# A graph kernel's first max walk: TensorE picks one row of each 26 from split rows in SBUF, with the products of the same turn laid around the pick

### What is the reference?

```python
def _pool_max(h, edge_src, edge_dst):
    pooled = jax.ops.segment_max(h[edge_src], edge_dst, num_segments=N)
    ...
# three times, with h = the nodes' rows after the step before:
#   update: own rows @ Wm[:, :256].T + pooled @ Wm[:, 256:].T + bm, relu (and a layer norm in steps 2 and 3)
# beside the first one, on x:
#   q, k = elu(x @ wq + bq) + 1, elu(x @ wk + bk) + 1;  v = x @ wv + bv
#   x + (q (k^T v) / (q sum(k) + 1e-6)) @ wo + bo
```

### What was edited?

- Walk 1 gets picks as well: step 25 of each turn, in bank 5 (`ONE_PICK`). Walks 2 and 3 keep their three (`THREE_PICKS`).
- The rows of `h` stay in SBUF from the stage that makes them (`layer.rows`), and are split into three bf16 parts by ScalarE and VectorE at the start of walk 1, behind the first credits to GpSimd, which can so fill the ring meanwhile. The buffer of the remainders is the walk's own `state`. TensorE waits for the whole split.
- The 75 matmuls of a pick are cut into four pieces (7, 6, 6 and 6 tiles), put between the products of the attention and the own product. Banks are dealt out anew to make room: the heads' spread in banks 0 and 1, their transposes in bank 3 alone, the output in bank 4.
- The bias of the own product and of the attention's output is added by one bf16 matmul over three rows (`SplitBias`) instead of a float32 one over one row, in all three walks.
- The node numbers are made once in the setup instead of by GpSimd at the start of walks 2 and 3.
- The own product of walk 1 is written over `layer.rows`. Update 3 runs while the buffers of parts are still held.
- TensorE does the pick of the turn between before it waits for the mixed work's weights and map.

```diff
-PICK_STEPS = (8, 17, 25)
-PICK_BANKS = (0, 1, 6)
+THREE_PICKS = ((8, 17, 25), (0, 1, 6))
+ONE_PICK = ((25,), (5,))
...
+            pool.iota(c.node_no[:, :], pattern=[[P, NT]], base=0, channel_multiplier=1)
...
     def prepare(self, vec):
-        vec.wait_ge(self.numbered, 1)
-        vec.tensor_copy(self.node[:, :], self.node_i[:, :]).then_inc(self.ready, 1)
+        vec.tensor_copy(self.node[:, :], self.c.node_no[:, :]).then_inc(self.ready, 1)
...
+    def all_scalar(self, act):
+        for g in range(G + 1):
+            if g < G:
+                self.high(act, g)
+            if g > 0:
+                self.mid(act, g - 1)
+
+    def all_vector(self, vec):
+        for g in range(G + 1):
+            if g < G:
+                self.rest(vec, g)
+            if g > 0:
+                self.low(vec, g - 1)
+        vec.wait_ge(self.low_ready, G)
...
+        split = None
+        if split_rows is not None:
+            split = SplitRows(c, name, split_rows, parts,
+                              state[:, 0:2 * J, :].rearrange("p (a j) d -> p a j d", a=2))
...
             for n, w in enumerate(work):
+                if n == 1 and which == "tensor":
+                    between(turn, w)
                 w.before(engine, which)
-                if n == 1:
+                if n == 1 and which != "tensor":
                     between(turn, w)
-                    turn += 1
+                turn += n == 1
...
         @block.gpsimd
         def _(pool):
-            if picks:
-                picks.number(pool)
...
+            if split:
+                split.all_vector(vec)
             if picks:
                 picks.prepare(vec)
...
             if picks:
                 picks.open(pe)
+            if split:
+                pe.wait_ge(split.low_ready, G)
...
         @block.scalar
         def _(act):
+            if split:
+                split.all_scalar(act)
...
 class KeyValue1
+    def picking_turn(self, eng, g, pick):
+        def aside(j):
+            if j >= 1:
+                pick(0, 0, *((0, 7), (7, 13), (13, 19), (19, NT))[j - 1])
+        self.turn(eng, "tensor", g, aside)
...
 class Mixed1
+        self.bx = SplitBias(c, sb, "mixed1_bx", c.dram["L1_gnn_bm1"], self.x_step)
+        self.bo = SplitBias(c, sb, "mixed1_bo", c.dram["L1_mix_bo"], self.o_step)
...
+            eng.wait_ge(self.bx.ready, 1)
+            eng.wait_ge(self.bo.ready, 1)
...
         if which == "vector":
+            self.bx.split(eng)
+            self.bo.split(eng)
...
+    def picking_turn(self, eng, g, pick):
+        pieces = {
+            "query 3": ((0, 0, 0, 7),), "own 1": ((0, 0, 7, 13),), "own 3": ((0, 0, 13, 19),),
+            "spread 1": ((0, 0, 19, NT),),
+            "out 0": ((1, 0, 0, 7),), "out 1": ((1, 0, 7, 13),), "out 2": ((1, 0, 13, 19),), "out 3": ((1, 0, 19, NT),),
+        }
+        def aside(place):
+            for piece in pieces.get(place, ()):
+                pick(*piece)
+        self.turn(eng, "tensor", g, aside)
...
-                eng.matmul(out, c.ones[0:1, :], self.bo[:, :], start=False, stop=True).then_inc(self.product, 1)
+                self.bo.add(eng, out).then_inc(self.product, 1)
+                aside(f"out {j}")
...
-def own_product(pe, c, bank, cols, w, b):
+def own_product(pe, bank, cols, w, bias):
     for k in range(KD):
         pe.matmul(bank, cols[k], w[:, k, :], start=(k == 0), stop=False)
-    return pe.matmul(bank, c.ones[0:1, :], b[:, :], start=False, stop=True)
+    return bias.add(pe, bank)
...
         self.rows = sb("rows", [P, NT, D])
-        self.own = sb("own", [P, NT, D])
+        self.own = self.rows
...
+                edge_walk(c, "walk1", d["h"], "max0", (kv, Mixed1(c, kv, layer)), parts=parts, pattern=ONE_PICK,
+                          split_rows=layer.rows)
                 update(c, "update1", layer, d["w_m1_t"], out_rows=d["a1"], parts=parts)
+                layer.own = Local(c, inner, "graph1")("own", [P, NT, D])
```

More of the change, by code:

```diff
@@ L86, in __init__ @@
         self.count_up = self.sb("count_up", [P, P], I32)
+        self.node_no = self.sb("node_no", [P, NT], I32)
         self.keep = self.sb("keep", [P, LANE + TURN])
@@ L616, in __init__ @@
         self.hot = sb("pick_hot", [P, self.K, NT, P], BF16)
[L617 to L621, removed]
+        self.ready, self.diag_ready, self.spread, self.hot_ready, self.picked = c.sems(
+            name, "pick_ready", "diag_ready", "src_spread", "hot_ready", "picked")
     def prepare(self, vec):
-        vec.wait_ge(self.numbered, 1)
-        vec.tensor_copy(self.node[:, :], self.node_i[:, :]).then_inc(self.ready, 1)
+        vec.tensor_copy(self.node[:, :], self.c.node_no[:, :]).then_inc(self.ready, 1)
         by_turn = self.c.src[:, :].rearrange("p (i n) -> p i n", n=TURN)
@@ L689, with __init__ @@
 class SplitRows:
-    def __init__(self, c, sb, name, rows, parts):
-        self.rows, self.parts = rows, parts
-        self.left = sb(f"{name}_left", [P, 2, J, D])
+    def __init__(self, c, name, rows, parts, left):
+        self.rows, self.parts, self.left = rows, parts, left
         self.high_ready, self.left_ready, self.mid_ready, self.low_ready = c.sems(
@@ L720, in low, with edge_walk @@
                           ).then_inc(self.low_ready, 1)
-def edge_walk(c, name, table, reduce, work=None, parts=None):
+def edge_walk(c, name, table, reduce, work=None, parts=None, pattern=None, split_rows=None):
     nc, dram = c.nc, c.dram
@@ L757, in edge_walk @@
         if parts is not None:
-            picks = RowPicks(c, sb, name, parts, PICK_STEPS, [c.bank[b][:, 0:D] for b in PICK_BANKS],
-                             c.bank[7][:, 0:P])
+            steps, banks = pattern
+            picks = RowPicks(c, sb, name, parts, steps, [c.bank[b][:, 0:D] for b in banks], c.bank[7][:, 0:P])
+        split = None
+        if split_rows is not None:
+            split = SplitRows(c, name, split_rows, parts,
+                              state[:, 0:2 * J, :].rearrange("p (a j) d -> p a j d", a=2))
         gathered = [n for n in range(TURN) if not picks or picks.slot(n) is None]
@@ L900, in group @@
                     return
[L901 to L909, removed]
+                w.picking_turn(pe, g, lambda r, s, first=0, end=NT: picks.pick(pe, i + r, s, walked, CREDIT, first, end))
             def between(i, w):
@@ L2053, in add, with finish_layer0 @@
         return pe.matmul(bank, self.ones[:, :], self.parts[:, :], start=False, stop=True)
-def finish_layer0(c, r):
+def finish_layer0(c, r, h):
     own, sb = stage(c, "finish0")
@@ L2071, in finish_layer0 @@
         cols = sb("cols", [P, KD, NP])
-        h = sb("h", [P, NT, D])
         z = share[:, 0, :, :]
@@ L2269, in first, with turn @@
             eng.sem_inc(self.used, J)
-    def turn(self, eng, which, g):
+    def picking_turn(self, eng, g, pick):
[3 more added lines that the diff above has]
+        self.turn(eng, "tensor", g, aside)
+    def turn(self, eng, which, g, aside=None):
         c = self.c
@@ L2275, in turn @@
         if which == "tensor":
+            if aside:
+                aside(-1)
             self.cols.wait(eng, g, 0)
@@ L2288, in turn @@
                     product(j + 1)
+                if aside:
+                    aside(j)
                 eng.wait_ge(self.key_ready, g * J + (j + 1))
@@ L2366, in buffers @@
         self.wo = sb("w_o", [P, KD, D])
-        self.bo = sb("b_o", [1, D])
         self.q = sb("q", [P, KD, GW])
@@ L2377, in buffers @@
             "heads_ready", "flipped", "heads_t_ready", "product", "added", "step")
+        self.x_step, self.o_step = c.sems("mixed1", "x_step", "o_step")
+        self.bx = SplitBias(c, sb, "mixed1_bx", c.dram["L1_gnn_bm1"], self.x_step)
+        self.bo = SplitBias(c, sb, "mixed1_bo", c.dram["L1_mix_bo"], self.o_step)
     def first(self, eng, which):
@@ L2383, in first @@
             eng.dma_start(self.wo[:, :, :], chunked(d["L1_mix_wo"])).then_inc(self.w_in, 16)
-            eng.dma_start(self.bo[:, :], one_row(d["L1_mix_bo"])).then_inc(self.w_in, 16)
             eng.dma_start(self.wx[:, :, :], chunked(d["w_m1_t"])[:, 0:KD, :]).then_inc(self.w_in, 16)
-            eng.dma_start(self.bx[:, :], one_row(d["L1_gnn_bm1"])).then_inc(self.w_in, 16)
+            self.bx.load(eng)
+            self.bo.load(eng)
             with c.nc.allow_non_contiguous_dma(reason="a bias as columns"):
@@ L2390, in before @@
     def before(self, eng, which):
-        eng.wait_ge(self.w_in, 6 * 16)
+        eng.wait_ge(self.w_in, 4 * 16)
         if which == "tensor":
+            eng.wait_ge(self.bx.ready, 1)
+            eng.wait_ge(self.bo.ready, 1)
             eng.wait_ge(self.kv.map_ready, 1)
@@ L2404, in between, with turn @@
         self.kv.between(eng, n)
-    def turn(self, eng, which, g):
+    def picking_turn(self, eng, g, pick):
[8 more added lines that the diff above has]
+        self.turn(eng, "tensor", g, aside)
+    def turn(self, eng, which, g, aside=lambda place: None):
```

(54 more changed lines are left out.)

8 lines of the change are left out of this document (2 added, 6 removed).

### Where does the old version spend its time?

How to read it: one execution, slowest core, us unless ns; L and a number is a source line. 1 busy time by engine, 2 the same in 40 slices (tenths; PEclk the granted TensorE clock), 3 DMA queues, 4 the chain that set the end, 5 groups by cost and what they waited for, 6 DMA issues and landing times. The chain is left out here.

```text
span 3035.4 us, 47256 instructions
## 1 busy us (share of the span) xinstructions
PE 2215.4 (73%) x13671; PEld 1722.0 (57%) x13671; DVE 1837.9 (61%) x3915; ACT 527.3 (17%) x1371; POOL 1881.1 (62%) x1944
## 2 busy tenths in 40 slices
PE   5547777567995644366666899999659999977484
PEld 3224555346995322133434788888548888866474
DVE  4556676463123645455554788878688887867534
ACT  3002111132233611011013000000220000005121
POOL 2777777633552067777775777777547777762374
PEclk8776888757997677565557899999879999987687
DMA  6666666625535266666664566666446666652246
GB/s 213 221 223 221 218 214 211 191 87 172 159 109 183 86 213 225 211 222 215 209 215 147 190 225 221 220 215 217 140 130 222 223 219 220 216 186 75 84 132 203
DMA packets 262287, 569.24 MB, mean 188 GB/s; under 512 B 56150, under 2 KB 122486, under 8 KB 262198
## 3 DMA queue, kind: packets, MB, share of 16 engines
q0 software_dynamic: 92016, 251.13, 29.2%
q1 hardware_dynamic: 166902, 313.80, 28.7%
q10 hardware_dynamic: 3280, 3.28, 0.3%
HBM read 303.88 MB, written 264.15 MB: 187 GB/s over the span
## 5 line engine op out<-in xcount | busy, mean ns | idle before, releaser
L840 DVE SCALAR_TENSOR_TENSOR walk_state<-walk_state,walk_mark,walk_ring 128x256 f32<-128x256 f32 x1568 | 759.2, 484 | 441.3 <-DMA walk_ring<-h,walk_idx 159.5
L802 POOL DMA_INDIRECT walk_ring<-a,walk_idx x736 | 718.5, 976 | 225.8 <-issue 145.7
L682 PE MATMUL bank<-graph_parts,walk_pick_hot 128*128 128x256 bf16 x7200 | 805.6, 273 | 0.0
L682 PEld LDWEIGHTS bank<-graph_parts,walk_pick_hot 128*128 128x128 bf16 x7200 | 702.5, 98 | 95.9 <-issue 8.6
L802 POOL DMA_INDIRECT walk_ring<-h,walk_idx x416 | 405.6, 975 | 247.2 <-DVE walk_state L852 119.3
L802 POOL DMA_INDIRECT walk_ring<-support,walk_idx x416 | 405.0, 974 | 186.8 <-issue 91.7
L659 DVE TENSOR_TENSOR walk_pick_hot<-bank,walk_node 128x3200 bf16<-128x3200 f32 x100 | 348.3, 3483 | 2.9 <-PE bank L667 2.9
L2015 DVE TENSOR_TENSOR experts_result<-bank,experts_down_b 128x256 f32<-128x256 f32 x120 | 50.9, 425 | 283.7 <-PE bank L1962 283.7
L1942 PE MATMUL bank<-experts_cols,experts_up_w 128*128 128x128 f32 x1472 | 193.1, 283 | 22.5 <-SPq L1902 14.7
L1942 PEld LDWEIGHTS bank<-experts_cols,experts_up_w 128*128 128x128 f32 x1472 | 182.0, 199 | 24.3 <-issue 22.4
L1962 PE MATMUL bank<-experts_down_w,experts_hidden 128*128 128x256 f32 x736 | 183.1, 387 | 0.0
(11 more groups left out here) (406 smaller groups left out, 2970.0 us busy)
## 6 DMA issues: line engine op xcount, KB each, us to landing
state<-walk_state SPq DMA_DIRECT2D x256, 512.0 KB
state<-walk_state SPq DMA_DIRECT2D x128, 384.0 KB
state<-walk_state SPq DMA_DIRECT2D x128, 256.0 KB
walk_mix_cols<-z_cols SPq DMA_DIRECT2D x20, 640.0 KB
walk_ring<-a,walk_idx POOLq DMA_INDIRECT x736
experts_up_w<-in_L_ffn_w SPq DMA_DIRECT2D x18, 512.0 KB
experts_down_w<-in_L_ffn_w SPq DMA_DIRECT2D x18, 512.0 KB, 5.1
walk_ring<-support,walk_idx POOLq DMA_INDIRECT x416
```

Source lines behind the costliest of these rows:

```text
L682: last = pe.matmul(self.picked_bank(s), self.hot[:, s, t, :], self.parts[:, t, part, :], start=(t == 0 and part == 0), stop=(t == NT - 1 a ...
L802: pool.indirect_dma_start(ring[:, j, :], None, table[:, :], bass.IndirectOffsetOnAxis(idx[:, h, j:j + 1], 0)).then_inc(arrived[j], 16)
L840: vec.scalar_tensor_tensor(out=state[:, j, :], in0=state[:, (j - 1) % RING, :], scalar=mark[:, h, j:j + 1], in1=row, op0=join, op1=merge). ...
```

### What were the times without the change?

| what | value |
|---|---|
| time, median of 3 runs | 3035.76 us |
| the profiled execution's own time, its span | 3037.14 us, 3035.4 us |
| busy share of TensorE, VectorE, ScalarE, GpSimd | 73%, 61%, 17%, 62% |
| gathers of walk 1 (table `h`), of walks 2 and 3 together (table `a`) | 416, 736 |
| first and last start of a gather of walk 1 | 1074.6, 1607.1 us |
| first and last start of a gather of walks 2 and 3 | 1673.3, 2706.4 us |
| mean granted TensorE clock of the core | 0.812 |

### Faster or slower?

Run time stayed within half a per cent, down by 0.17%.

| | kernel before | kernel after |
|---|---|---|
| median of 22 runs each | 3037.05 us | 3032.86 us |
| ratio after / before, 95% interval | | 0.9983 (0.9977 to 0.9989) |
| the profiled execution's own time, its span | 3037.14, 3035.4 us | 3034.30, 3032.6 us |
| mean granted TensorE clock of the core | 0.812 | 0.849 |

So the change makes the kernel faster by 0.17%, about 5 us. That is a third of what was forecast (15 us), and above the range (3013 to 3031).

The account below looks back on a forecast made before the run. The prediction took GpSimd's one gather per row to pace the edge walk. Its terms, -20.5 (gathers) + 4 (row split) + 1.5 = -15 us, gave 3021 us, range 3013 to 3031.

Parts of the forecast that it names:

- 16 gathers off GpSimd's path, 20.5 us: Walk 1: TensorE takes one row of each 26, leaving 400 of 416 gathers; 16 x 1.28 = 20.5 us saved.
- The split of the rows costs 4 us at the start of walk 1: Walk 1's start: VectorE's first row comes 10 us later, but GpSimd's first fill hides all but some 4 us.
- The forecast's own terms (15 and 2.5 us): Walk 1's row split: ten VectorE operations, 15 us, plus about 2.5 us of start and preparation.
- TensorE finds room, because its clock rises; late pieces cost 1 to 2 us: Walk 1: TensorE fits 75 more matmuls into a 32 us turn as its clock rises; some late pieces cost 1 to 2 us.
- The strongest way to the slower side: Walk 1: clock stays near 0.5, VectorE waits for picks, five groups cost 35 us, total 3054 us; slower overall given 0.09.
- The bias splits fall into the fill of the ring, 0 to 1 us: The bias splits fall into the fill of the ring, or into its slack, costing 0 to 1 us.
- The node numbers bring nothing: Node numbers leave a place where GpSimd waited for VectorE anyway, so moving them changes 0 us.

### Why the prediction missed

The forecast was 3021 us; the kernel took 3032.86 us. The main cause of the small gain: picking 16 rows of walk 1 on TensorE did save about 15 us (with those rows gathered again and no split of the rows, all else kept, the ratio to the kernel before was 1.0033 instead of 0.9983), and about 9 us of it were given back by the bf16 bias of the own product in walks 2 and 3, which must be split into its parts at the start of each walk. With the float32 bias back in those two walks alone the kernel took 3024.77 us, ratio 0.9954 (0.9941 to 0.9967).

- **16 gathers off GpSimd's path, 20.5 us.** Right. GpSimd paces the walk, and after its first 40 us walk 1 ran at the old pace, 344 gathers in 440 us in both kernels.
- **The split of the rows costs 4 us at the start of walk 1.** Right in kind, short in size: five gathers of the first 40 us were lost, 5 x 1.26 = 6.3 us. The forecast's own terms (15 and 2.5 us) put VectorE's first row 17.5 us after the first gather, though it wrote 1093.5, which is 19; measured were 16.0 us. That is inside the 16.4 us of the first fill, so by the forecast's way of counting nothing would have been lost. What decides is the fourth row, for which GpSimd waits once 15 gathers are out: it came 24.9 us after the first gather instead of 19.2. GpSimd stood idle for 5.57 us there instead of 1.71, which makes 3.9 us. The other 2.2 us are slower gathers during the split, one every 1.46 us instead of 1.26 (12 starts in 16.0 us). The fourth row was late because VectorE builds its first one-hot matrix (3.5 us) ahead of it and because TensorE gave the credit for the attention's columns behind its wait for the split, so that their load went out at 16 us instead of 6. With the credit moved ahead of the wait GpSimd's longest wait was 2.2 us, 28 gathers went out instead of 26, and the kernel took 3027.74 us, ratio 0.9963 (0.9949 to 0.9976).
- **TensorE finds room, because its clock rises; late pieces cost 1 to 2 us.** Right on the room. In a mixed stretch 164 matmuls instead of 61 ran in the same 36 us; TensorE was 25.7 us busy instead of 26.1, and its granted clock 0.86 instead of 0.50. Over 310 us of mixed turns it was 218 us busy instead of 210, at 0.87 instead of 0.58. With the lighter biases but no picks it was 175 us busy and the clock stayed at 0.58, so room came from both, and the higher clock from the picks. The late pieces cost next to nothing: VectorE waited 0.4 us for picks in 310 us. The strongest way to the slower side, a clock that stays near 0.5 and makes TensorE the bottleneck of walk 1, did not happen. The Trainium skill, "TensorE: Matmul & The Clock Gate", Part 1, says that the array runs throttled by default and that activity releases the throttle. The trace agrees with that rule: the added matmuls were partly paid by the faster clock of the old ones.
- **The bias splits fall into the fill of the ring, 0 to 1 us.** This step failed. It covered walks 2 and 3 too, and there the eight operations put VectorE's first row at 12.4 us instead of 9.0 behind the first gather, and the first picked row at 23.4 instead of 20.2. The forecast took the fill of the ring, 13 gathers or 16.4 us, for slack that hides them. But the full ring is not what the walk waits for next: after three rows VectorE builds a one-hot matrix for 3.5 us, and soon after comes a row that TensorE must have picked, which takes it 10 us after its own start. Two to three gathers per walk were lost, and each of the two walks took 3.5 us more. With the split done but its result unused and the float32 bias in its place, so that TensorE did not wait for the parts, the ratio was 0.9968 (0.9958 to 0.9977). So TensorE's wait carries a share; that VectorE's delay carries the rest is likely, not shown, as this interval overlaps that of the kernel without any split.
- **The node numbers bring nothing.** Not tested by itself; in the trace before the first gather of walk 2 waited for VectorE's fill of the state, not for the numbers, and from update 1's first fetch to that gather it is 49.7 us in both kernels.

Walk 1 alone came out near the forecast, 14.4 us shorter against 15, in part by luck: its split cost 2 us more than forecast, its late pieces over 1 us less. What was missing is that a change made for walk 1 was also made to the class that walks 2 and 3 use. With the float32 bias in walks 2 and 3 and the early credit in walk 1 together, the kernel took 3020.53 us, ratio 0.9947 (0.9932 to 0.9963).

Left open: 15 us won in walk 1 less 9 us for the bias is 6; the measured 5 us is within the intervals. Of the 9 us the traces show 5 to 7 in walks 2 and 3 themselves. Some 2 us more may lie behind them: in layer 1's mixture of experts the time from the first to the last fetch of rows was 140.5 us in the kernel after and 139.9 to 140.6 us in the three others that split the bias in walks 2 and 3, but 138.0 to 138.2 us in the four kernels that don't, the one before among them. No run shows why. Moving the buffers of the node numbers and of the layer's rows alone gave 1.0000 (0.9991 to 1.0009), so a cost of up to 2.7 us from their places is neither shown nor excluded.

### What carries over to other kernels?

A pipeline's fill (here the first gathers, which run until every buffer of the ring is taken) hides start work only up to the first consumer that is not fed by the fill: look in the timeline at which engine is waited for next (here a one-hot build and TensorE's first pick), and count the slack to that. When a shared helper is changed for one stage, price it in each stage that calls it, at its start and in its steady state; here a lighter matmul bought nothing in walks paced by GpSimd and cost 3.5 us in each. And a credit that needs nothing should stand ahead of a wait, not behind it: moving one cut GpSimd's longest wait from 5.6 to 2.2 us.

### What did the runs show of the hardware?

- **Gathers are issued slower beside operations of VectorE that read two operands from SBUF.** During the split of walk 1 (12 gathers, then the kernel before over the same length, 14 gathers) one took 1.110 us in the median instead of 0.949:

```profile
L817 POOL DMA_INDIRECT walk_ring<-h,walk_idx x12: 989/1110/1297, 1076.4 to 1092.4; - x12
```

```profile
L802 POOL DMA_INDIRECT walk_ring<-h,walk_idx x14: 942/949/1151, 1074.6 to 1091.1; - x14
```

  During the 3.48 us build of the one-hot matrix, which reads one operand from PSUM and one from SBUF, gathers take the usual 0.95 us. ScalarE works beside VectorE during the split of the rows, but one short operation of VectorE without it shows the same: in the kernel before a gather beside the joining of a row, which reads the state and the ring from SBUF, took 1.15 us.

```profile
1085.76 0.48 DVE L840 SCALAR_TENSOR_TENSOR walk_state<-walk_state,walk_mark,walk_ring 128x256 f32<-128x256 f32 x1 [0.17 <-DMA walk_ring<-h,walk_idx]
...
1085.91 1.15 POOL L802 DMA_INDIRECT walk_ring<-h,walk_idx  x1 [0.31 <-DVE walk_state L840]
```

  The Trainium skill, "GPSIMD Engine Reference", section 1 (Specifications), says that GpSimd's SBUF interfaces are shared with VectorE, with contention where, among other cases, VectorE's instruction has two SBUF inputs. The trace agrees with that rule: the subtractions of the split and the joining of a row have two, the build of the one-hot matrix has one.

- **More matmuls, hardly more busy time of TensorE.** The attention's output products in walk 1 are the same 100 matmuls before (L2441) and after (L2488). With picks standing between them one took 456 ns instead of 673, the granted clock being higher. With the lighter biases and no picks it took 671 ns. The three lines are of the kernel before, the kernel after, and the one with all rows of walk 1 gathered again:

```profile
L2441 PE MATMUL bank<-walk_w_o,walk_heads_t 128*128 128x256 f32 x100 | 51.7, 673 | 36.7 <-DVE x_acc L2493 27.4 <-ACT walk_heads_t L2456 9.2
```

```profile
L2488 PE MATMUL bank<-walk_w_o,walk_heads_t 128*128 128x256 f32 x100 | 32.7, 456 | 15.6 <-ACT walk_heads_t L2504 10.2 <-DVE x_acc L2541 5.3
```

```profile
L2488 PE MATMUL bank<-walk_w_o,walk_heads_t 128*128 128x256 f32 x100 | 51.5, 671 | 47.5 <-DVE x_acc L2541 40.5 <-ACT walk_heads_t L2504 7.0
```
